# Grouping one message product of an edge stage: scalar features times weights first, or times edge vectors first

### What does this kernel compute?

```python
g0 = f0[edge_src]          # gathered, 32 scalar features
g1 = f1[edge_src]          # gathered, 32 features x 3
e0, e1 = edge_attr[:, :1], edge_attr[:, 1:]
outA = wA * g0 * e0
outB = wB * jnp.einsum('euk,ek->eu', g1, e1) / SQRT3
outC = (wC * g0)[..., None] * e1[:, None, :]
outD = wD[..., None] * g1 * e0[..., None]
```

### Which lines change?

The messages of kind C were formed as (g0 x e1) x wC, two products of 128x768. Now they are (wC x g0) x e1, one product of 128x256 and one of 128x768. The PSUM operand moves from the last wide product to the new narrow one.

```diff
-        g0e = sb("g0e", [P, T, 3, MUL])
+        cg = sb("cg", [P, T, MUL])
...
                     dve.tensor_tensor(ge[:], g1, e1[:, :, :, None].to_broadcast(wide), ALU.mult
                                       ).then_inc(chain_sem, 1)
 
-                    dve.tensor_tensor(g0e[:], g0[:, :, None, :].to_broadcast(wide),
-                                      e1[:, :, :, None].to_broadcast(wide), ALU.mult).then_inc(chain_sem, 1)
-
                     dve.wait_ge(ad_ready, g + 1)
+                    dve.tensor_tensor(cg[:], w[:, :, 2 * MUL:3 * MUL], g0, ALU.mult).then_inc(chain_sem, 1)
...
                     dve.tensor_tensor(msg_bc[:, b, :, MUL:D].rearrange("p t (k u) -> p t k u", k=3),
-                                      w[:, :, None, 2 * MUL:3 * MUL].to_broadcast(wide), g0e[:], ALU.mult)
+                                      cg[:, :, None, :].to_broadcast(wide),
+                                      e1[:, :, :, None].to_broadcast(wide), ALU.mult)
```

### What did one profiled run look like?

One profiled execution on the slowest core, in us unless ns is written; L12 is line 12 of the kernel. 1 busy time (PEld: TensorE's weight loads), 2 busy tenths in 40 slices (PEclk: granted clock), 3 DMA queues, 4 the chain that ended last, 5 costly groups with the idle time before them and its releaser, 6 DMA issues. The chain is left out here.

```text
span 8346.5 us, 126872 instructions
## 1 busy us (share of the span) xinstructions
PE 7125.3 (85%) x39386; PEld 5923.1 (71%) x39387; DVE 4887.8 (59%) x8091; ACT 3997.9 (48%) x7572; POOL 3699.2 (44%) x3516
## 2 busy tenths in 40 slices
PE   5999996999998999987888888888888888888884
PEld 3666664888876888876777777777777777777774
DVE  8999995333334333346555555555555555555556
ACT  4999995666665666653222222222222222222224
POOL 2111110000001000015777777777777777777774
PEclk9999998999999999998777777777777778777776
DMA  3666666555545555544222222222222222222223
GB/s 74 140 141 135 143 135 162 146 145 145 146 122 156 146 146 144 145 140 128 75 76 75 75 75 76 75 75 76 75 75 76 75 75 75 76 75 75 75 70 101
DMA packets 623441, 884.05 MB, mean 106 GB/s; under 512 B 197341, under 2 KB 511164, under 8 KB 616912
## 3 DMA queue, kind: packets, MB, share of 16 engines
q1 hardware_dynamic: 496126, 496.93, 21.4%
q0 software_dynamic: 114320, 377.25, 19.2%
q10 hardware_dynamic: 12738, 6.40, 0.3%
HBM read 684.41 MB, written 195.81 MB: 105 GB/s over the span
## 5 line engine op out<-in xcount | busy, mean ns | idle before, releaser
L1469 POOL DMA_INDIRECT t_rows<-table,t_ends x3224 | 3371.2, 1046 | 1009.0 <-issue 966.4
L909 ACT ACTIVATE c_wide_act<-c_raw 128x1024 fp32r<-128x1024 uint8 (+1 forms) x1400 | 1458.0, 1044 | 648.3 <-PE c_sums L980 641.3
L1570 PEld LDWEIGHTS t_sums<-t_hot,t_msg_ad 128*128 128x128 f32 x6464 | 993.2, 240 | 1075.2 <-issue 1073.7
L1570 PE MATMUL t_sums<-t_hot,t_msg_ad 128*128 x6464 | 1031.8, 327 | 791.0 <-DVE t_hot L1658 791.0
L961 DVE CAST c_wide_dve<-c_raw 128x1024 fp32r<-128x1024 uint8 (+1 forms) x1400 | 770.6, 552 | 1354.0 <-PE c_sums L980 1353.9
L980 PE MATMUL c_sums<-c_wide_act,c_parts 128*128 128x512 f32 (+1 forms) x5600 | 1487.2, 388 | 68.2 <-DVE c_parts L945 60.2
L1481 ACT ACTIVATE t_scal_t<-t_turned 128x512 f32<-128x512 f32 x403 | 240.6, 597 | 2509.6 <-PE t_turned L1529 2509.6
L1623 DVE TENSOR_TENSOR t_ge<-t_rows,t_attrs 128x768 f32<-128x768 f32 x403 | 386.2, 958 | 1695.6 <-DMA t_rows<-table,t_ends 1520.2
L980 PEld LDWEIGHTS c_sums<-c_wide_act,c_parts 128*128 128x128 f32 x5600 | 1046.0, 189 | 289.0 <-issue 78.2
L980 PE MATMUL c_sums<-c_wide_dve,c_parts 128*128 128x512 f32 (+1 forms) x4200 | 1171.3, 387 | 0.0
L677 ACT ACTIVATE a_a_sb<-a_sums 128x784 bf16<-128x784 f32 x1568 | 1140.6, 942 | 24.6 <-PE a_sums L645 24.2
(11 more groups left out here) (196 smaller groups left out, 6152.8 us busy)
## 6 DMA issues: line engine op xcount, KB each, us to landing
c_raw<-a_dram SPq DMA_DIRECT2D x672, 448.0 KB, 3.5
a_dram<-a_a_sb POOLq DMA_DIRECT2D x49, 3136.0 KB, 18.2
t_scal<-in_edge_attr SPq DMA_DIRECT2D x403, 256.0 KB
t_rows<-table,t_ends POOLq DMA_INDIRECT x3224
t_ends<-in_edges SPq DMA_DIRECT2D x403, 8.0 KB
t_attrs<-in_edge_attr SPq DMA_DIRECT2D x403, 16.0 KB
c_raw<-a_dram SPq DMA_DIRECT2D x28, 224.0 KB, 2.5
table<-n_out SPq DMA_DIRECT2D x24, 256.0 KB, 2.3
```

What stands on the lines that cost most here:

```text
L909: act.activation(to, of, ACT.Copy).then_inc(act_wide, 1)
L1469: pool.indirect_dma_start(out=rows[:, slot, t, :], out_offset=None, in_=table, in_offset=bass.IndirectOffsetOnAxis(ap=ends[:, slot, t:t + ...
L1570: pe.matmul(sums[:, of, 0:WIDE], msg_ad[:, slot % 2, t, :], hot[:, of, t, :], start=t == 0, stop=t == T - 1)
```

### How fast was the old version?

| what | value |
|---|---|
| the profiled execution's own time | 8348.33 us |
| its span | 8346.5 us |
| edge stage, first to last gather issued by GpSimd | 3820.8 to 8173.3 us |
| busy from 6600 to 7200 us: PE, DVE, ACT, POOL | 490.43, 354.42, 158.35, 465.00 us |
| granted TensorE clock there, DMA share | 0.79, 0.29 |
| L1469, POOL, gather, x3224 | mean 1046 ns, least 940, median 944, greatest 1729 |
| L1623, L1626, L1630, L1639, DVE, 128x768 products, from 4600 to 8200 us | mean 958, 951, 951, 947 ns |
| L1632, L1643, DVE, 128x256 products, same stretch | mean 418, 413 ns |
| L1636, DVE, reduction, same stretch | mean 1033 ns |

### What was expected?

GpSimd's gathers were taken to bound the edge stage. Delays of 0.38 + 0.3 + 0.7, given as 1.37 in place of 0.87 us, cost 0.49 us in each of 403 groups, about 195 us: 8545 us, range 8150 to 8575 us.

### Did it help?

New time over old: 0.9776, so faster.

The change made the kernel faster: 8162.8 us (median of four runs, 8158.81 to 8163.55) against 8350.23 us before (8346.68 to 8353.33), a ratio of 0.9776 with a 95% interval of 0.9764 to 0.9788. The profiled execution has a span of 8161.0 us, 185.5 us less than the one before.

A forecast was written before the change was run, and what follows sets the result against it.

The forecast's parts named there:

- GpSimd sets the pace, VectorE's saving is worth nothing by itself: Edge stage: GpSimd's gathers set the pace; the change saves VectorE about 0.53 us a group, off the path.
- A gather waits, shortly after its start, for the end of a running product with both inputs in SBUF: Edge stage: 0.04 us after its start a gather waits for a running SBUF-only VectorE product to end.
- The second gather is caught by the narrow product for about 0.3 us: Second disturbed gather of a group, 1.20 us after the first product ends: waits about 0.3 us for the narrow product.
- The third gather is then held 0.7 us by the last wide product: Third gather, 2.73 us after the first product ends: starts inside the last wide product, now SBUF-only, waiting about 0.7 us.
- The way to the other side, about 8155 us if the gather slips in: Second gather slips ahead of the narrow product, third starts in the reduction: only 0.38 us of delay, about 8155 us.
- the likeliest case, 8545 us: Second and third gathers both held: 0.49 us more in each of 403 groups; chance of slower 0.52.
- The sum 0.38 + 0.3 + 0.7: Delays of three gathers in a group after the change, given as 1.37 us in place of 0.87 us.

### Why was the prediction wrong?

The main cause of the measured outcome: GpSimd's gathers set the pace of the edge stage, and the change freed one of the two gathers in each group of eight that had been held up by a VectorE product with both inputs in SBUF. (A gather is "held" by what it takes beyond the 0.944 us of an undisturbed one.) That gather took 1.43 us before and 0.94 us after; over the stage the gathers took 183.1 us less, the stage was 183.1 us shorter, and the kernel went from 8350.23 to 8162.8 us. VectorE's 0.53 us a group was not what was gained.

- **GpSimd sets the pace, VectorE's saving is worth nothing by itself: right.** VectorE still waited 1502.9 us for rows after the change. With one reduction of about 1 us added to VectorE's work at the end of each group, more than the change had saved, the changed kernel took 8176.32 us where the kernel before took 8335.76 us.
- **A gather waits, shortly after its start, for the end of a running product with both inputs in SBUF: right.** With only two adjacent products of the changed kernel exchanged (the narrow one of kind A ahead of the wide one of kind D), it took 8406.32 us, about 252 us more, and one gather in each group was held 0.68 us by a wide product. With the short product made wide, it took 8337.77 us, no gain over the 8341.06 us of the kernel before, and the second disturbed gather was held 0.484 us, against 0.488 before the change. In the traces of both kernels and of six variants no gather was held that began in a reduction or in a product that reads PSUM. The Trainium skill, page "SBUF — State Buffer", section "Who interferes with whom", says that a DVE instruction with two SBUF inputs contends with a GpSimd instruction that reads SBUF; by that rule a gather that reads its offsets from SBUF would be held by just such products, and the traces agree (1.43 us inside one, 0.94 us inside one that reads PSUM).
- **The second gather is caught by the narrow product for about 0.3 us: wrong, and this is the step that failed.** The prediction placed the gather's start and the narrow product's start at the same moment, 1.20 us after the first product gives way, and decided the tie for VectorE, with no row for it but the reading that a gather begins to wait 0.04 us after its start. The tie went to the gather in every one of the 320 groups looked at: none was held, though the product had started first, by 0.02 us at most, in 296 of them, and the narrow product took 0.46 us in place of 0.42. It is not that a narrow product can't hold: with the narrow product moved 0.13 us ahead, by cutting the product ahead of it in two, this gather was held 0.153 us and the kernel took 8206.23 us.
- **The trace of the kernel before could have settled the tie.** Five of its gathers start within 0.02 us of a product with both inputs in SBUF, and none of them is held. One of them, POOL and then DVE, starts 0.015 us after the product, takes 0.94 us, and the product takes 1.00 us in place of 0.95:

```profile
3982.56 0.94 POOL L1469 DMA_INDIRECT t_rows<-table,t_ends  x1 [0.30 <-issue]
```

```profile
3982.55 1.00 DVE L1626 TENSOR_TENSOR t_g0e<-t_rows,t_attrs 128x768 f32<-128x768 f32 x1
```

- **The third gather is then held 0.7 us by the last wide product: wrong as a consequence.** The third starts 3.33 us after the group's first product, in the reduction, which runs from 2.57 us until the last wide product starts at 3.52, and is free. With the two products exchanged, where the second gather was held, the third did start inside that last product and was held 0.683 us, so the term was sized well for the branch that did not come.
- **The way to the other side, about 8155 us if the gather slips in: that is what happened**, with gathers held 0.352 us a group where 0.38 was said, and 8162.8 us. The time lies within the stated range of 8150 to 8575 us; the likeliest case, 8545 us, and the direction were wrong. A tie of 0.05 us was worth about 390 us, and the rows that were shown could not settle it. (The sum 0.38 + 0.3 + 0.7 is 1.38 and not 1.37 us, which changes nothing.)

The Trainium skill, the same page, section "SBUF: two separate sides", says of the port pair that VectorE and GpSimd share that whichever instruction starts first gets it for its whole length, and that the other fully blocks. By that rule one of the two would have waited for the other's end: the gather about 0.3 us, or the narrow product the gather's 0.94 us. The traces differ: the gather took its undisturbed 0.94 us, and the product was 0.04 us longer (0.46 in place of 0.42). The measurement decides here.

What stays open: why the first of the disturbed gathers starts at a different point in some kernels (0.50 us after the group's first product in the changed kernel, 0.36 us with the two products exchanged in the kernel before, 0.93 us with them exchanged in the changed one). The rows of a group landed 1.9 to 2.4 us after its last gather. The 256 KB load of edge features moved in some of these kernels too, but the landing doesn't follow it simply: rows landed 1.88 us after the gather both where the load was issued 0.78 us ahead of the gather's start and where, with a reduction added in the middle of a group, it was issued 0.85 us behind it. No run moved the load alone.

### What carries over to other kernels?

Where GpSimd's gathers set the pace, look at the longest of them and at what VectorE runs in the moment at which they start: in this kernel products with both inputs in SBUF stretched them, reductions and products that read PSUM did not. What counts is then not how much VectorE does but where in the gathers' rhythm its products fall, so a reordering of equal work can be worth several per cent (here 8406.32 us against about 8154 us), and a small shift anywhere can give back what it gained elsewhere. When a sum hangs on two starts that fall together, forecast both branches, and search the whole trace for the few places where the two happen to start together already: here there were five, and all fell the same way.

### What did the runs show of the hardware that was not expected?

- A gather and a VectorE product that start together both go through: the gather unharmed at 0.94 us, the product 0.04 us longer (0.46 for 0.42 us, 0.99 for 0.95 us). In the traces of both kernels and of the six variants 1212 gathers began up to 0.03 us after the start of a product with both inputs in SBUF, and one of them was held. Of the 5704 that began later in one, and at least 0.08 us before it gave way, all but one were held.
- A hold ends 0.08 us before the product's last result, where the next VectorE instruction can begin: the gather ends about 0.90 us after that point. It does so when the next one begins there and has both inputs in SBUF too (6903.60 to 6904.49 in the kernel before), and when nothing begins there (6909.54 to 6910.44 with the halved product).
- The rows of a group landed 1.88 us after the eighth gather's end where the feature load had been issued 0.78 us ahead of that gather's start, and 2.30 us after where it was issued 0.24 us behind it (medians). That the load is the cause is not shown.
